# Block-diagonal keys and values by transfers within SBUF in a linear-attention and expert kernel

## The diff under test

Keys and values are spread by DMA instead. The low and high keys lie side by side in `k_parts`; per step 16 transfers on SP copy them into `kx`, one for each group of 8 partitions (one head), and 16 more copy `v_tok` into `vx`. GpSimd zeroes `vx` and one of the two `kx` once; the other `kx` serves step 0, which still goes by masks on VectorE. The transposed projection of v, its masked copies, transposes and copies are gone, as are the masked copies of the keys of steps 1 to 3. With it, the inverse root of the normalizations comes from ScalarE (Ln, then Exp) with one refining step on VectorE instead of a bit-trick seed and three; the division by `den` takes two tiles at a time; the banks of PSUM are dealt anew; the loads of the first-layer weights stand between the new transfers on SP.

```diff
+                def spread_keys(s):
+                    sp.wait_ge(act_khi, s + 1)
+                    sp.wait_ge(dve_klo, s + 1)
+                    if s >= 2:
+                        sp.wait_ge(pe_qk, GROUPS * (s - 1))
+                    for r in range(GROUPS):
+                        for k in range(HG):
+                            rows_k = slice(r * CHUNK + k * D, r * CHUNK + (k + 1) * D)
+                            sp.dma_start(kx[s % 2][rows_k, :, :, k, :].rearrange("p x c m -> p (x c) m"),
+                                         k_parts[rows_k, :, :].rearrange("p x (c m) -> p (x c) m", m=CHUNK)
+                                         ).then_inc(kx_rows[s % 2], 16)
+                def spread_values(s):
+                    sp.wait_ge(act_vt, 2 * s + 2)
+                    if s >= 2:
+                        sp.wait_ge(pe_o, HALF * (s - 1))
+                    for c in range(CPT):
+                        for k in range(HG):
+                            cols = slice(k * D, (k + 1) * D)
+                            sp.dma_start(vx[s % 2][k * CHUNK:(k + 1) * CHUNK, c * HALF:(c + 1) * HALF, :, cols]
+                                         .rearrange("p j g d -> p (j g) d"),
+                                         v_tok[s % 2][c * CHUNK:(c + 1) * CHUNK, :, :, cols]
+                                         .rearrange("p j g d -> p (j g) d")).then_inc(vx_rows[s % 2], 16)
+                spread_values(0)
+                for s in range(1, STEPS):
+                    if s > 1:
+                        load_w1(3 * s - 3)
+                        load_w1(3 * s - 2)
+                        load_w1(3 * s - 1)
+                    spread_keys(s)
+                    spread_values(s)
...
+            for h in range(2):
+                g.memset(vx[h][:, :, :, 0:NUM].rearrange("p c g n -> p (c g) n"), 0.0)
+            g.memset(kx[1].rearrange("p x c k m -> p (x c k m)"), 0.0).then_inc(cleared, 1)
...
+            def root(r, x, n):
+                logs = root_log[:, 0:x.shape[1]]
+                act.wait_ge(dve_var, n)
+                a.activation(logs, x, ACT.Ln)
+                act.drain()
+                a.activation(r, logs, ACT.Exp, scale=-0.5).then_inc(act_root, 1)
...
-                    for k in range(HG):
-                        last = a.activation(vx_t[h][:, :, k, :], ps[:, bank_v, :].rearrange("p (c m) -> p c m", m=CHUNK),
-                                            ACT.Copy, scale=head_mask[:, k:k + 1])
-                    last.then_inc(act_vTx, 1)
...
-                        for k in range(HG):
-                            last = a.activation(kx_lo[h][:, :, k, :],
-                                                k_lo[h][:, :].rearrange("p (c m) -> p c m", m=CHUNK),
-                                                ACT.Copy, scale=head_mask[:, k:k + 1])
-                        last.then_inc(act_kx, 1)
...
                 if first == 0:
                     pe.wait_ge(dve_qlo, s + 1)
                     if s:
-                        pe.wait_ge(act_kx, s)
-                    pe.wait_ge(dve_kx, s + 1)
+                        pe.wait_ge(kx_rows[s % 2], 16 * HEADS * ((s + 1) // 2))
+                    else:
+                        pe.wait_ge(dve_kx, 1)
...
                 if j == 0:
-                    pe.wait_ge(act_vx, CPT * (s + 1))
+                    pe.wait_ge(vx_rows[s % 2], 16 * CPT * HG * (s // 2 + 1))
...
-                if has_a:
-                    if s:
-                        pe.wait_ge(act_eq, s + 1)
-                    mm(ps[:, banks_of(s)[2], :], w_t[:, 2 * E:], h_t[h][:, :]).then_inc(pe_vT, 1)
...
-                if has_a:
-                    spread(s, 0)
-                    spread(s, 1)
...
```

More of the change, by code:

```diff
@@ L125, in build @@
         var = sb("var", [TILES])
+        var2 = sb("var2", [HALF])
+        root_log = sb("root_log", [TILES])
         rs_a = sb("rs_a", [TILES])
@@ L138, in build @@
         q_lo = two("q_lo", [W], F16)
-        k_hi = one("k_hi", [W], F16)
-        k_lo = one("k_lo", [W], F16)
+        k_parts = sb("k_parts", [2, W], F16)
+        k_hi = [k_parts[:, 0, :]] * 2
+        k_lo = [k_parts[:, 1, :]] * 2
         kx_all = sb("kx_all", [2, 2, CPH, HG, CHUNK], F16)
-        kx_hi = [kx_all[:, 0, h, :, :, :] for h in range(2)]
-        kx_lo = [kx_all[:, 1, h, :, :, :] for h in range(2)]
+        kx = [kx_all[:, h, :, :, :, :] for h in range(2)]
         k_tok = two("k_tok", [HALF, P])
@@ L153, in build @@
         state = two("state", [HALF + 1, OW])
-        den = two("den", [HEADS])
-        rden = two("rden", [HEADS])
+        den = two("den", [2, HEADS])
+        rden = two("rden", [2, HEADS])
         heads_out = one("heads_out", [HALF, E])
@@ L239, in build @@
         const = sem("const")
-        masks = sem("masks")
+        cleared = sem("cleared")
+        vx_rows = [sem(f"vx_rows_{k}") for k in range(2)]
+        kx_rows = [sem(f"kx_rows_{k}") for k in range(2)]
         setup_pe = sem("setup_pe")
@@ L246, in build @@
         dve_stats = sem("dve_stats")
+        dve_var = sem("dve_var")
+        act_root = sem("act_root")
         b2_ready = sem("b2_ready")
@@ L352, in banks_of @@
         def banks_of(s):
-            return (3, 2, 0, 1, 5) if s == 0 else (3, 2, 3, 2, 3)
+            return (3, 2, 1, 5) if s == 0 else (3, 2, 3, 2)
         block = ctx.enter_context(nc.Block())
@@ L375, in _, with load_w1 @@
                     sp.dma_start(w2[:, e, :, :], w2_v[:, e % EXPERTS, :, :]).then_inc(in_w2, 16)
-                for e in range(EXPERTS + 1):
+                def load_w1(e):
                     if e >= 3:
@@ new lines, in _ @@
+                for e in range(3):
+                    load_w1(e)
+                sp.wait_ge(const, 1)
+                sp.dma_start(sorted_d[0:EXPERTS * REGION, :].rearrange("(g r) c -> r g c", g=EXPERTS)[0:P, :, :],
+                             rows[0][:, 0:1, :].broadcast_to([P, EXPERTS, REC])).then_inc(zeroed, 16)
+                sp.dma_start(sorted_d[EXPERTS * REGION:, :], rows[0][:, 0, :]).then_inc(zeroed, 16)
+                sp.wait_ge(cleared, 1)
+                spread_values(0)
[6 more added lines that the diff above has]
+                    spread_values(s)
@@ L546, in _ @@
             a = nc.scalar
+            a.preload_act_table_set("natural_log_exp_and_others")
+            def root(r, x, n):
[4 more added lines that the diff above has]
+                a.activation(r, logs, ACT.Exp, scale=-0.5).then_inc(act_root, 1)
+            root(rstd[:, 0:HALF], var[:, 0:HALF], 1)
             act.wait_ge(setup_pe, 1)
@@ L571, in high_parts @@
                 act.wait_ge(dve_k, s + 1)
+                if s >= 2:
+                    act.wait_ge(kx_rows[(s - 1) % 2], 16 * HEADS * (s // 2))
                 a.activation(k_hi[s % 2][:, :], k_t[s % 2][:, :], ACT.Copy, scale=SPREAD).then_inc(act_khi, 1)
@@ L592, in _ @@
                         act.wait_ge(pe_aT, c + 1 + n)
-                        a.activation(a_t[0][:, n * 2 * P:(n + 1) * 2 * P], ps[:, 4 + n, 0:2 * P],
+                        a.activation(a_t[0][:, n * 2 * P:(n + 1) * 2 * P], ps[:, n, 0:2 * P],
                                      ACT.Copy).then_inc(act_aT, 1)
+                if has_c and not has_a:
+                    root(rstd2[:, :], var2[:, :], 3 + c)
                 if has_a:
                     act.wait_ge(pe_xT, s + 1)
-                    bank_q, bank_k, bank_v, *bank_kv = banks_of(s)
+                    bank_q, bank_k, *bank_kv = banks_of(s)
                     a.activation(h_t[h][:, :], ps[:, 2, :], ACT.Identity, scale=col_ca1[:, b:b + 1],
                                  bias=col_sa[:, b:b + 1]).then_inc(act_h, 1)
+                    if has_c:
+                        root(rstd2[:, :], var2[:, :], 3 + c)
                     act.wait_ge(pe_q, s + 1)
@@ L612, in _ @@
                         high_parts(s)
[L614 to L618, removed]
-                    for k in range(HG):
-                        last = a.activation(vx_t[h][:, :, k, :], ps[:, bank_v, :].rearrange("p (c m) -> p c m", m=CHUNK),
-                                            ACT.Copy, scale=head_mask[:, k:k + 1])
-                    last.then_inc(act_vTx, 1)
+                        root(rstd[:, HALF:], var[:, HALF:], 2)
                     if s:
@@ L630, in _ @@
                             act.wait_ge(dve_kt, 2 * s - 1 + n)
+                        if s >= 2:
+                            act.wait_ge(vx_rows[s % 2], 16 * CPT * HG * (s // 2))
                         a.activation(e_kt[h][:, two_tiles, :], kv[:, :, 0:P], ACT.Exp)
@@ L640, in _ @@
                     high_h(c)
-                if has_a:
-                    spread_values(s, 0)
-                    spread_values(s, 1)
-                    if s:
-                        act.wait_ge(dve_klo, s + 1)
-                        for k in range(HG):
-                            last = a.activation(kx_lo[h][:, :, k, :],
```

(115 more changed lines are left out.)

34 lines of the change are left out of this document (4 added, 30 removed).

## The program it belongs to

```
h = layernorm(x) * (1 + ca) + sa                  # x: 2 x 1024 x 128
q, k, v = split(h @ W_qkv.T)                      # 16 heads of 8
q, k = (elu(q) + 1) * scale, elu(k) + 1
for each chunk of 32 tokens:                      # S, Z carried along the sequence
    attn = (q k^T) * causal
    num, den = attn v + q S, attn.sum(-1) + q Z
    S, Z = S + k^T v, Z + k.sum
x = x + ga * ((num / den) @ W_out.T)
h = layernorm(x) * (1 + cb) + sb
e = int(h[0] + h[1]) mod 8                        # experts e and e+1 of 8, weight 1/2 each
x = x + gb * sum over both of (relu(h @ W1 + b1) @ W2 + b2) / 2
```

## Baseline

| | us |
|---|---|
| median of 3 runs (230.13 to 238.06) | 234.24 |
| the profiled execution: its own time | 234.24 |
| its span | 232.4 |
| busy PE / weight load / DVE / ACT / POOL | 191.3 / 158.9 / 166.2 / 111.9 / 79.3 |

### One profiled run, no edit

How to read it: one execution, slowest core, us unless ns; L and a number is a source line. 1 busy time by engine, 2 the same in 40 slices (tenths; PEclk the granted TensorE clock), 3 DMA queues, 4 the chain that set the end, 5 groups by cost and what they waited for, 6 DMA issues and landing times.

```text
span 232.4 us, 7783 instructions
## 1 busy us (share of the span) xinstructions
PE 191.3 (82%) x2753; PEld 158.9 (68%) x2753; DVE 166.2 (72%) x609; ACT 111.9 (48%) x322; POOL 79.3 (34%) x137
## 2 busy tenths in 40 slices
PE   0589969999978899778569669991999999999960
PEld 0434726687657766666457449990999999999960
DVE  3689884778799858998888688376666576676630
ACT  2146722992499047951010128740646766666530
POOL 6040387000006700456536602063523234423331
PEclk9999976999999889999755778999599999999997
DMA  5999400004000400030003351033722332110000
GB/s 152 296 298 348 157 0 3 1 3 140 3 0 4 138 3 4 3 137 3 3 26 115 140 139 37 0 138 92 195 79 64 88 95 82 49 32 17 24 11 0
DMA packets 15450, 18.12 MB, mean 78 GB/s; under 512 B 1536, under 2 KB 12965, under 8 KB 15412
## 3 DMA queue, kind: packets, MB, share of 16 engines
q1 hardware_dynamic: 13652, 13.39, 20.0%
q0 software_dynamic: 1760, 4.23, 5.1%
HBM read 11.60 MB, written 6.47 MB: 78 GB/s over the span
## 4 chain that ended last, share of the span: by engine, by line
PE 48%; DVE 23%; issue 7%; DMA 6%; DVEq 4%; POOL 4%; ACT 3%; SPq 2%; POOLq 0%
PE ps L1173 43%; PE ps L1176 3%; POOL sorted_rows L503 3%; DVE part L827 2%; DMA sorted_rows<-rows,place_i 2%; DMA part_a<-sorted_rows 2%; DVE stats L717 2%; DMA b_rows<-in_L_ffn_b 2%; DVEq L831 2%; DVE attn L819 1%; DVE xn L871 1%; DVE xn L877 1%; DVE state L833 1%; POOL xn L512 1%; DVE kx_all L1086 1%
## 5 line engine op out<-in xcount | busy, mean ns | idle before, releaser
L672 ACT ACTIVATE part<-ps,b_now 128x128 f32<-128x128 f32 x148 | 40.9, 380 | 11.7 <-PE ps L1173 11.4
L1173 PE MATMUL ps<-w,part 128*128 x368 | 46.2, 279 | 0.3 <-ACT part L672 0.2
L1173 PEld LDWEIGHTS ps<-w,part 128*128 128x128 f32 x368 | 43.1, 193 | 0.5 <-issue 0.5
L538 POOL DMA_INDIRECT out_rows<-arena,dst_i x23 | 26.3, 1143 | 45.9 <-DVE arena L1152 42.8
L1173 PE MATMUL ps<-v_tok,k_tok 32*128 32x144 f32 (+3 forms) x128 | 29.5, 354 | 6.8 <-DVE part L827 6.8
L1173 PEld LDWEIGHTS ps<-v_tok,k_tok 32*128 32x128 f32 (+3 forms) x128 | 20.4, 209 | 18.9 <-DVE part L827 7.8
L503 POOL DMA_INDIRECT sorted_rows<-rows,place_i x16 | 17.4, 1086 | 31.8 <-DVE place_i L924 28.2
L1173 PE MATMUL ps<-h_cols,kx_all 128*128 128x128 f16 x384 | 26.8, 232 | 0.0
L1173 PEld LDWEIGHTS ps<-h_cols,kx_all 128*128 128x128 f16 x384 | 24.8, 105 | 0.0
L666 ACT ACTIVATE h_cols<-ps 128x256 f16<-128x256 f16 x23 | 8.8, 384 | 22.8 <-PE ps L1412 22.8
L1173 PE MATMUL ps<-part_a,w_t 128*128 128x512 f32 x24 | 16.9, 812 | 1.8 <-ACT part_a L598 1.8
(11 more groups left out here) (219 smaller groups left out, 384.8 us busy)
## 6 DMA issues: line engine op xcount, KB each, us to landing
part_a<-sorted_rows SPq DMA_DIRECT2D x23, 194.0 KB, 2.4
w<-in_L_ffn_W SPq DMA_DIRECT2D x9, 256.0 KB, 6.0
w_in<-in_L_ffn_W SPq DMA_DIRECT2D x9, 256.0 KB, 3.5
sorted_rows<-rows SPq DMA_DIRECT2D x1, 1552.0 KB, 8.2
x_all<-in_L_attn_x SPq DMA_DIRECT2D x1, 768.0 KB, 6.2
part<-in_L_ffn_b SPq DMA_DIRECT2D x1, 512.0 KB, 6.6
wmod<-in_L_wmod SPq DMA_DIRECT2D x1, 384.0 KB
out_rows<-arena,dst_i POOLq DMA_INDIRECT x23
```

The lines of the kernel that those rows point to most:

```text
L538: g.indirect_dma_start(out=out_d, out_offset=bass.IndirectOffsetOnAxis(ap=dst_i[:, n:n + 1], axis=0), in_=done[:, n, :], in_offset=None, b ...
L672: last = a.activation(hid[n % 2][:, x, f, :], ps[:, 2 * (n % 2) + x, f * P:(f + 1) * P], ACT.Relu, bias=b1_now[:, n, x * FC + f:x * FC + f ...
L1173: return nc.tensor.matmul(out, lhsT, rhs, start=start, stop=stop, **k)
```

## Forecast, written ahead of the run

The prediction took the ring from spread keys through TensorE, ScalarE and VectorE to the next low keys as the bound. Three turns 4 us later make 12 us, less 4 at the ends, 8 us slower: 241 us, range 224 to 270.

## Timing with the edit

The kernel now needs 13.4% more time.

The changed kernel takes 262.91 us (median of 12 runs, 261.34 to 264.52) where the kernel before, on the same chip, takes 233.29 us (230.13 to 238.06). The ratio is 1.134, with a 95% interval of 1.129 to 1.139: 13% slower. Every ratio compares only the fast runs of both kernels, those within 1.5% of a kernel's fastest, so it can differ from the quotient of the medians beside it.

What follows compares the result with a forecast made beforehand.

Steps and rivals of the forecast that it cites:

- the price of the spreading in a turn: Between low keys and attention products: transfers take an estimated 12 us instead of 5.8, so 6 us later a turn.
- the sign of the ends: At the kernel's start and tail: the change was to save some 4 us there.
- That ring, and not any busy share, sets the time: Attention part: the loop from spread keys through TensorE, ScalarE and VectorE to the next low keys sets the pace.
- Some 12 us from the low keys to the landed keys: Each turn's 16 key transfers: issues cost 7 to 12 us, short runs 10 us or more; 12 us with landing.
- 12 us for the 5.8: 6 us later a turn: From low keys to attention products: 12 us of transfers replace 5.8 us taken as spreading, 6 us later a turn.
- 4 net after the root steps: Per turn: 6 us later from key spreading, less an estimated 2 us from two of three root steps removed.
- The start and the tail give some 4 us more: Outside the three turns, at the kernel's start and tail: a gain of some 4 us.
- The values' slack: Value transfers with 32-byte runs: some 20 us of slack, but late too if a run costs 54 ns, beyond 270 us.
- The strongest way to the other side: Keys land within the old 5.8 us, roots and ends give about 10 us: 224 us; chance of faster 0.31.

## Review

### Why the prediction was wrong

The direction was right and the size was not: 8 us slower was forecast, 30 measured, within the range that was given. The forecast was the sum of three turns that come later by 4 us each (6 for the spreading of the keys, less 2 from shorter roots), less 4 us at the start and in the tail. Measured in the profiles: 2.3 us more at the start, 7.0 more a turn on average (5.2, 8.6 and 7.3), 5.7 more in the tail up to the first expert products and 1.4 more in the expert slots, 30.4 in all. Two steps failed: the price of the spreading in a turn, and the sign of the ends.

**The main cause.** Spreading the keys by 16 transfers a step from one queue puts 11.7 us of issuing and 1.8 us of landing between the low part of the keys, the last that VectorE computes of them, and TensorE's attention products, three times. TensorE waits 28.2 us there in all. With the keys by masked copies and everything else as changed, the kernel took 235.18 us, a ratio of 1.025 to the kernel before on its chip instead of 1.134.

**"That ring, and not any busy share, sets the time": right after the change, not at this point before it.** The prediction said that the chain from the spread keys through TensorE and VectorE to the next low keys sets the pace. In the changed kernel it does: ScalarE lost a fifth of its work and the kernel became slower. Before the change the ring did not close over the spread keys: those of step 2 were done at 73.62, and the products came at 76.44 because TensorE was still at the outputs of the step before.

**"Some 12 us from the low keys to the landed keys": right in size, half right in cause.** 13.5 us were measured. The prediction gave two reasons, issues of 0.45 to 0.75 us each, and short runs that keep eight engines busy for 10 us or more. Only the first holds. A short run of bytes took about 8 ns of an engine's time; with half the runs in each transfer the 16 issues took 11.68 us as before and the kernel 260.24 us; with half the transfers on a second queue it took 247.5 us.

**"12 us for the 5.8: 6 us later a turn": failed, mis-sized by what was subtracted.** The prediction took the old distance of 5.8 us from the low keys to the products as the time of the spreading. The spreading took 3.0 of it; the rest was TensorE's own work, which the change itself shortens. With the keys by masked copies and everything else as changed, the products follow the low keys after 4.3, 3.3 and 3.0 us. Against that the transfers cost 9.3 to 10.8 us a turn instead of 6. Measured from turn to turn, with the lower clock behind them, they cost 9.1, 10.2 and 10.4 us, some 30 us in all.

**"4 net after the root steps": 7.0 measured.** With the keys by masked copies, the rest of the change makes a turn 2.9 us shorter on average (23.2, 22.3 and 23.9 us instead of 27.2, 23.9 and 27.0), more than the 2 us that were booked for the roots. But it lies elsewhere: between the low keys and the products, where the transposes and copies of the values went away, which the prediction had put mostly off the ring; which of the edits gives it was not isolated. The stretch with the roots, from the products to the next low keys, took 19.0 and 20.9 us in steps 1 and 2, against 18.1 and 21.2 before.

In the changed kernel that stretch took 19.0 and 20.5 us, although VectorE did get faster: from the first sum of the residual to the low part of q it needs 10.2 us instead of 11.6. TensorE's granted clock, low after the wait, had a mean of 0.82 and 0.79 there, against 1.00 and 0.92 before. With idle products that filled the wait, the same stretches took 16.6 and 17.1 us at full clock and the kernel 257.54 us. The prediction had priced the wait and not what the wait does to the work behind it.

**"The start and the tail give some 4 us more": failed, 9.4 us lost instead.** The prediction named no row for this term. From the products of the last step to the first expert products it takes 40.1 us instead of 34.4. About 3 of these are ScalarE's new root of the last step, which stands in program order ahead of the first expert slots and waits 6.2 us for statistics while the sorted rows have landed; moved behind them, the products start 1.1 us after the rows instead of 4.2. The other 2.5 us or so of the tail were not isolated (divisions of two tiles at a time and the later transposes lie there, and the granted clock was 0.63 instead of 0.75), nor were the 1.4 us in the expert slots. At the start, the first attention products came 2.3 us later than before: GpSimd's 3.5 us of zeroing stood against VectorE's short operations on the path. Built on the kernel with the keys by masks and the root moved, leaving the zeroing out brought these products from 27.31 to 22.29 us, 3 us sooner than before the change, and the kernel took 230.19 us, 0.983 of the kernel before.

**The values' slack: right.** They have as many transfers a step on the same queue, and no wait of TensorE's for them remains when the keys are spread by masks. In the changed kernel those of step 1 are issued by 69.58 and take some 2.0 us more to land; the outputs that read them start at 78.2.

**The strongest way to the other side**, issues and runs cheap enough for the old 5.8 us: the runs were cheap, the issues were not.

### What to carry to other kernels

Count transfers, not bytes or runs, when a layout is made by many small ones: if the consumer comes soon after the producer, the sum of the issues in one queue, here 0.73 us each, is most of the latency. A second queue shortened it here; fewer transfers should, which no run tried. Work whose result is needed a whole turn later, like the values here, can bear that. Before an old distance is subtracted from a new one, look at what ends it: here it was TensorE's own work and not the spreading that the transfers replaced. When an engine gets a new duty that waits, look at what stands behind it in its program order, and when GpSimd gets bulk zeroing, at what VectorE does in that time.

### What the runs showed of the hardware

- A transfer within SBUF of 256 or of 128 runs of 64 bytes over 8 partitions takes the same 0.73 us from issue to issue on one queue; one of 512 runs of 32 bytes over 32 partitions takes 0.70 to 0.74. Where two queues issued together, each took 0.81 to 0.84 in steps 2 and 3. The cost is not the same for every transfer: the first loads of the kernel took 0.40 to 0.48 us to issue.
- A run of 32 or 64 bytes occupied a DMA engine for 8 ns on average, worked out from the shares of the queue before and after the change.
- A VectorE operation on two columns, 0.17 us before, lasted 3.36 us beside a GpSimd fill of 3.51 us.
- TensorE's granted clock averaged 0.77 in the wait of 7.2 us and 0.60 in those of 10.3 and 10.7 us, and 1.00 where idle products filled them; the stretches behind the first two took 19.0 and 20.5 us against 16.6 and 17.1 for the same work.
